# Reordering VectorE's and ScalarE's work in the first chunks of a transformer layer, and four extra products on TensorE at the start

## What was changed

VectorE's program of a chunk is put in another order: `norm(c + 3)` goes from the front of the body to behind the output addition, and so behind `copy_products` and `choose`; the row sums of the last group go from ahead of the first chunk's split to behind the third chunk's choice; the second chunk's split goes ahead of the first output addition; and the inverse roots of the last group go from ahead of the fourth chunk's copies to behind the second output addition, ahead of the fourth chunk's split. ScalarE's sixteen late squares are spread otherwise: none in chunk 0, five between the relus of chunk 1 (two, one and two), eleven at its end. The second chunk's queries and keys swap their PSUM banks, so that its first product waits for nothing and its second for the copy of the first queries. Before its first real work TensorE multiplies a tile of ones by itself four times.

```diff
-            warm = tmp("warm", [P, 2])
+            warm = tmp("warm", [P, P])
+            warmed = tmp("warmed", [P, 1])
...
-                nc.vector.memset(warm[:, 0:1], 1.0).then_inc(s_warm, 1)
+                nc.vector.memset(warm[:, :], 1.0).then_inc(s_warm, 1)
...
+            def run_up(pe):
+
+                pe.wait_ge(s_warm, 1)
+                for _ in range(4):
+                    nc.tensor.matmul(psum[:, 7, :].rearrange("p (n w) -> p n w", n=CT), warm[:, :],
+                                     warm[:, :].unsqueeze(1).to_broadcast([P, CT, P]), start=True, stop=True)
...
-    LATE_SQUARES = {(0, 2, 0): range(2 * NT, 2 * NT + 2), (1, 0, 0): range(2 * NT + 12, 2 * NT + 14),
-                    (1, 0, 1): range(2 * NT + 14, TILES)}
+    LATE_SQUARES = {(1, 0): range(2 * NT, 2 * NT + 2), (1, 1): range(2 * NT + 2, 2 * NT + 3),
+                    (1, 2): range(2 * NT + 3, 2 * NT + 5), (1, 4): range(2 * NT + 5, TILES)}
...
-        return FIRST_QK_BANKS[j] if c == 0 else QK_BANKS[j]
+        return FIRST_QK_BANKS[j] if c == 0 else QK_BANKS[1 - j] if c == 1 else QK_BANKS[j]
...
-            if c == 1:
-                pe.wait_ge(qk_copied, 1)
-            elif c >= 2:
+            if c >= 2:
                 pe.wait_ge(vx_copied, (c - 1) * CT + (CT if c == 2 else 3))
             for j, w in enumerate((wq, wk)):
+                if c == 1 and j == 1:
+                    pe.wait_ge(qk_copied, 1)
...
                 if c == 1 and n == 3:
-                    pe.wait_ge(qk_copied, 3)
+                    pe.wait_ge(qk_copied, 4)
...
+        norms.run_up(pe)
         norms.wait_front(pe)
...
-                    if (c, f, k) in LATE_SQUARES:
-                        norms.square(act, 3, LATE_SQUARES[c, f, k])
+                    if k == 0 and (c, f) in LATE_SQUARES:
+                        norms.square(act, 3, LATE_SQUARES[c, f])
...
                     gate(c + 1)
+                    if (c, 1) in LATE_SQUARES:
+                        norms.square(act, 3, LATE_SQUARES[c, 1])
...
-            if c == 0:
-                norms.square(act, 3, range(2 * NT + 2, 2 * NT + 12))
+            if (c, NF) in LATE_SQUARES:
+                norms.square(act, 3, LATE_SQUARES[c, NF])
...
         gate_sum(0, 0)
-        norms.row_sums(dve, 3)
-        norms.means(dve, 3)
         split_qk(0, 0)
...
-            if c + 3 < CHUNKS and c != 1:
-                norm(c + 3, 1 - par)
             if c + 1 < CHUNKS:
                 gate_sum(c + 1, 1 - par)
-            if c == 1:
-                norms.rsqrt(dve, 3)
-                norm(c + 3, 1 - par)
             if c + 2 < CHUNKS:
                 copy_products(c + 2, par)
                 choose(c + 2, par)
+            if c == 0:
+                norms.row_sums(dve, 3)
+                norms.means(dve, 3)
+                split_qk(1, 1)
             if c + 1 < CHUNKS:
                 add_output(dve, c, par)
-            if c == 0:
-                split_qk(1, 1)
+            if c == 1:
+                norms.rsqrt(dve, 3)
+            if c + 3 < CHUNKS:
+                norm(c + 3, 1 - par)
             if c + 3 < CHUNKS:
                 split_qk(c + 2, par)
```

More of the change, by code:

```diff
@@ L308, in start_scalar @@
                 act.wait_ge(s_warm, 1)
-                nc.scalar.activation(warm[:, 1:2], warm[:, 0:1], ACT.Sqrt)
+                nc.scalar.activation(warmed[:, :], warm[:, 0:1], ACT.Sqrt)
                 square(act, 0)
@@ L317, in load_exp @@
                 act.wait_ge(s_root, 3)
-                nc.scalar.activation(warm[:, 1:2], warm[:, 0:1], ACT.Exp)
+                nc.scalar.activation(warmed[:, :], warm[:, 0:1], ACT.Exp)
+            def run_up(pe):
[3 more added lines that the diff above has]
+                                     warm[:, :].unsqueeze(1).to_broadcast([P, CT, P]), start=True, stop=True)
             norms = Steps()
+            norms.run_up = run_up
             norms.load_exp = load_exp
```

## What the kernel has to compute

```python
# x: (4, 1024, 128) f32; 16 heads of 8; 8 experts of rank 16, top 2, feed-forward width 512
xn = (x - mean(x)) / sqrt(var(x) + 1e-5)
# attention with the ALiBi bias
q, k, v = split(xn @ W_qkv + b_qkv)
scores = q @ k.T / sqrt(8) + slope[h] * minimum(s - t, 0)
attn = softmax(scores) @ v @ W_proj + b_proj
# experts: shared weights wi, wo, and a low-rank part for each expert
gates = softmax(xn @ gate_w.T + gate_b); top_v, top_i = top_k(gates, 2)
for e in range(8):
    gate = (top_i == e).sum(-1) * top_v.sum(-1)
    h = relu(xn @ wi.T + bi + (xn @ lora_A[e].T) @ lora_B[e].T)
    ffn += gate * (h @ wo.T + bo)
out = x + attn + ffn
```

## Where the time went without the edit

| what | value |
|---|---|
| median of three runs | 840.66 us |
| the profiled execution, its own time | 840.92 us |
| its span in the profile | 839.1 us |
| busy: TensorE, VectorE, ScalarE, GpSimd | 97%, 92%, 73%, 38% |
| TensorE in the chain that ended last | 91% |
| waits of TensorE between 80 and 230 us, all together | 2.4 us |
| a subtraction of the split (L986), from the timeline | 0.69 us at 50.45 us, 1.66 us at 54.02 us |
| the fifth chunk's norm (L239 x4), from the timeline | 66.38 us, lasting 2.06 us |
| the inverse roots of the last group (L199 to L215), from the timeline | 61.74 us to 66.3 us |

### Its profile

How to read it: one execution, slowest core, us unless ns; L and a number is a source line. 1 busy time by engine, 2 the same in 40 slices (tenths; PEclk the granted TensorE clock), 3 DMA queues, 4 the chain that set the end, 5 groups by cost and what they waited for, 6 DMA issues and landing times.

```text
span 839.1 us, 24647 instructions
## 1 busy us (share of the span) xinstructions
PE 810.2 (97%) x8492; PEld 361.4 (43%) x8492; DVE 768.1 (92%) x1473; ACT 616.0 (73%) x808; POOL 321.4 (38%) x542
## 2 busy tenths in 40 slices
PE   5888999999999999999999999999999999999998
PEld 3445565444444434434344434344444343444445
DVE  6988785898999999999999999999999999999933
ACT  6663555336788788788888787887888788787884
POOL 1443555343333334333333334334333333343341
PEclk9999999999999999999999999999999999999999
DMA  6238433020111111111111111111111111112002
GB/s 178 66 98 198 112 92 83 2 75 2 42 42 42 43 44 46 56 52 43 45 40 40 40 40 40 40 40 40 40 40 41 41 40 48 53 46 54 3 27 77
DMA packets 42037, 46.02 MB, mean 55 GB/s; under 512 B 7516, under 2 KB 30812, under 8 KB 41992
## 3 DMA queue, kind: packets, MB, share of 16 engines
q1 hardware_dynamic: 41992, 45.43, 19.8%
HBM read 30.33 MB, written 14.68 MB: 54 GB/s over the span
## 4 chain that ended last, share of the span: by engine, by line
PE 91%; DVE 4%; issue 1%; ACT 1%; DMA 1%; SPq 1%; POOL 0%; DVEq 0%; POOLq 0%; ACTq 0%
PE psum L1346 34%; PE psum L450 21%; PE psum L1314 17%; PE psum L800 3%; PE psum L779 3%; PE psum L771 2%; PE psum L765 2%; PE psum L739 1%; PE psum L722 1%; PE psum L1382 1%; DVE res L980 1%; PE psum L1357 1%; SPq L1118 1%; PE psum L528 1%; PE psum L749 1%
## 5 line engine op out<-in xcount | busy, mean ns | idle before, releaser
L487 DVE TENSOR_REDUCE negmax<-psum 128x1 f32<-128x512 f32 x976 | 589.9, 683 | 7.4 <-PE psum L450 7.3
L1456 ACT ACTIVATE probs<-psum 128x1024 f32<-128x1024 f32 x512 | 497.2, 1022 | 120.6 <-PE psum L1314 120.3
L1277 POOL TENSOR_TENSOR probs<-probs,factor 128x256 f32<-128x256 f32 x256 | 187.1, 731 | 382.6 <-ACT probs L1456 382.5
L1346 PE MATMUL psum<-probs,v_stage 128*32 128x256 f32 x4096 | 324.3, 391 | 1.0 <-issue 0.6
L450 PE MATMUL psum<-k_stage,q_stage 63*128 63x128 bf16 (+7 forms) x1792 | 245.2, 289 | 1.6 <-DVE negmax L472 0.6
L1314 PE MATMUL psum<-q_stage,k_stage 63*128 63x128 bf16 (+7 forms) x1792 | 217.2, 287 | 2.4 <-issue 1.4
L450 PEld LDWEIGHTS psum<-k_stage,q_stage 63*128 63x128 bf16 (+1 forms) x1792 | 110.9, 94 | 154.3 <-issue 94.7
L1346 PEld LDWEIGHTS psum<-probs,v_stage 128*32 128x32 f32 x4096 | 82.0, 108 | 117.0 <-issue 109.9
L1314 PEld LDWEIGHTS psum<-q_stage,k_stage 63*128 63x128 bf16 (+1 forms) x1792 | 80.9, 94 | 113.4 <-ACT probs L1456 88.2
L681 POOL TENSOR_TENSOR hid<-relu 128x512 f32<-128x512 f32 x32 | 42.5, 1343 | 72.3 <-ACT relu L921 71.9
L913 ACT ACTIVATE relu<-psum,bcol 128x512 f32<-128x512 f32 x32 | 22.0, 687 | 58.9 <-PE psum L771 58.9
(11 more groups left out here) (99 smaller groups left out, 460.0 us busy)
## 6 DMA issues: line engine op xcount, KB each, us to landing
k_stage<-k_parts SPq DMA_DIRECT2D x64, 192.0 KB
q_parts<-parts SPq DMA_DIRECT2D x48, 128.0 KB, 2.4
k_parts<-parts SPq DMA_DIRECT2D x48, 128.0 KB, 2.4
q_stage<-q_parts SPq DMA_DIRECT2D x64, 96.0 KB
factor<-in_factors SPq DMA_DIRECT2D x32, 128.0 KB, 2.5
k_stage<-in_k_rows SPq DMA_DIRECT2D x64, 48.0 KB
out<-acc SPq DMA_DIRECT2D x8, 256.0 KB, 2.3
q_stage<-in_const_rows SPq DMA_DIRECT2D x64, 6.0 KB
```

Source lines behind the costliest of these rows:

```text
L487: nc.vector.tensor_reduce(negmax[:, slot_of(v), j, a, h:h + 1], psum[:, bank, :], AX_X, ALU.max, negate=True).then_inc(half_used, 1)
L1277: nc.gpsimd.tensor_tensor(tile, tile, factor[:, slot], ALU.mult).then_inc(d_ready, 1)
L1346: ins = nc.tensor.matmul(y_ps[g:g + VP, cols], v_stage[:, slot, i, a, :], probs[:, (2 * i + c) % PROBS, a, cols], start=(i == 0 and begins ...
L1456: nc.scalar.activation(probs[:, n % PROBS], psum[:, bank:bank + 2, :], ACT.Exp).then_inc(e_ready, 1)
```

## On the chip

The kernel needs nearly the same time, 0.48% less.

The kernel after takes 837.4 us (median of 19 runs, 834.39 to 839.97) against 841.35 us before (838.75 to 842.83): a ratio of 0.9952, 95% interval 0.9943 to 0.9962. It is faster by 0.48%, 4.0 us, a third of the 12 us that were forecast, and it lies above the forecast range of 823.5 to 835 us. The spans of the profiled executions are 836.4 and 839.1 us.

The account below looks back on a forecast made before the run. TensorE was taken to set the pace in the first 75 us. Waits and low clock gave 13.3 us, the start 1 us, less 2 us for late copies: about 12 us off 840.7, so 828.5 us, between 823.5 and 835.

Parts of the forecast that it names:

- which engine sets the pace: First 75 us: TensorE was said to set the pace, its idle stretches being waits on ScalarE and VectorE.
- what TensorE is ahead by behind this stretch reaches the end: After the first 75 us TensorE runs nearly without a gap, so what it gains early should reach the end.
- ScalarE's squares and the late row sums: Second expert: squares waiting for row sums or ahead of relus hold TensorE 1.90 and 2.71 us, plus 1.8 us low clock.
- the waits on VectorE's copies: Value products: late copies by VectorE hold TensorE 1.58 and 3.72 us, plus 1.6 us lost at the output product.
- what VectorE's longer queue costs: Between third and fourth choice: about 12 us of VectorE work makes the fourth chunk's copies late; 2 us taken off.
- the prediction's other terms: Gains before the 2 us deduction: 13.3 us for TensorE's waits and low clock, 1 us for the first products.
- the strongest way to the other side: Splits slowed beside GpSimd, fourth copies 5 us late, relus and roots late: about 845 us; 0.03 for slower.
- the start: Four products before the first real work at most halve the first value products, 3.89 us; 1 us counted.
- the low clock: TensorE's slower rate after long gaps, granted clock 0.57 in 52 to 56 us; also claimed for the first value products.
- One reading of the prediction: In 52 to 56 us, four products were said to take about 3.7 us instead of 1.9, some 1.8 us lost.

## Review

### Why the prediction was too large

**What sets the measured outcome.** The change gains 4.0 us (ratio 0.9952) and not 12 because VectorE, with GpSimd at work beside it, cannot finish its steps in time in either order. A norm or split step that meets a GpSimd operation takes 0.7 to 1.1 us longer than alone: the fourth chunk's norm took 4.72 us where it takes 1.11 beside an idle GpSimd. With the change's program for VectorE untouched, and GpSimd's operations in two chunks cut to a few columns (the rest of those results left out), the kernel took 829.45 us (ratio 0.9862), 7.6 us less than the change by the ratios.

**Wrong: which engine sets the pace.** The prediction said that TensorE sets it in the first 75 us, and added up TensorE's waits. The chain of work that ended last, followed back from TensorE's last instruction by what released each piece (start, length, engine), says otherwise, first in the kernel before and then in the change:

```profile
15.18 1.73 PE psum L722 x4
...
66.38 2.06 DVE xn L239 x4
68.71 0.21 DVE xa L972
68.96 0.71 PE psum L739 x2
```
```profile
61.95 0.46 PE psum L748 x2
...
84.62 1.05 PE psum L748 x2
```

Before the change TensorE is not in the chain between 16.9 and 69.0 us; some 31 of the last 50 us of that stretch are VectorE's, and the waits on ScalarE's squares are not in it. In the change the chain is VectorE's from 19 to 84.6 us, but for 5.4 us of TensorE from 57.0 us on and short pauses between instructions. With GpSimd light in both chunks the chain is TensorE's from 47.2 us on. So where GpSimd is busy, a wait of TensorE that is taken away in this stretch mostly comes back as a wait for VectorE. The two timelines of VectorE suggest where the 4.0 us come from: before, it stood idle for 2.9 us ahead of the first output addition (the line below, from its waits), and the new order fills that time. No run tests this.

```profile
DVE acc L1105 <- POOL acc L661: 2.9, 1, 2.9
```

**Right: what TensorE is ahead by behind this stretch reaches the end.** It was 3.7 us ahead at the sixth chunk's transposes and at the attention stage, and the kernel is 4.0 us faster.

**Right in mechanism: ScalarE's squares and the late row sums.** TensorE's waits on them, 1.90 and 2.71 us with 1.8 us of low clock behind the second, fell to 0.89 and 0.15 us with no slow stretch. In time this shows where VectorE does not hold the pace, and there it makes up most of the gain: with GpSimd light in both, the new order is 5.2 us faster than the old (ratios 0.9862 and 0.9924), and 4.5 us (0.9870) without the four products at the start.

**Wrong: the waits on VectorE's copies as a matter of order.** The prediction counted 1.6 + 3.7 us of waits and 1.6 us of low clock as caused by work standing in the wrong place. The old order with GpSimd light in the second and third chunks no longer has the 3.72 us wait, though norm and roots still stand ahead of the copies, and that kernel took 834.47 us (0.9924, 6.4 us under the kernel before). The earlier wait of 1.58 us was only halved by the change; its share in the cause stays open, since GpSimd's work there was not touched in any run. The place of the norm decides only which product of TensorE waits: with the norm moved ahead again, beside a busy GpSimd, the wait of 3.67 us on the norm became one of 3.92 us on the copies, and the time stayed at 837.46 us. The roots were not moved by themselves in any run.

**Wrong in size: what VectorE's longer queue costs.** The prediction took off 2 us for row sums, two splits, an output addition and a norm between two choices. The traces show 8.9 us: 3.67 us at the fourth chunk's transposes with 1.5 us of slow work behind it, and 1.96 us at the fifth chunk's values with 1.8 us behind it. This term makes up most of the miss. Added to the 3.7 us of lead that is left, it gives 12.6 us, where the prediction's other terms come to 14.3; the 1.7 us between them are less than what is left of the old waits (0.89, 0.83 and 0.15 us) and two small new ones (0.51 and 0.42 us at 18.44 and 23.93 us). With GpSimd light the lead was 12.5 us. The mechanism had been named, as the strongest way to the other side, and given too little weight. A row for it was there: in the kernel before, a split step of 0.69 us took 1.66 us beside GpSimd. In the change, seven operations of GpSimd, each of 1.06 us or more, lie nearly back to back from 47.5 to 56.9 us, in just the stretch into which the norm was put.

**Half right: the start.** The four products nearly halve the time of the first value products (2.05 us instead of 3.89); the profile's granted clock is 1.00 from 8 to 16 us in both kernels, so only the durations show the slower rate that the prediction called the low clock. Of this 1 us was counted; without the products the kernel took 837.89 us (0.9960, 0.9945 to 0.9975), which can't be told from the change. TensorE was 1.5 us ahead at the first output product, and waited it off for VectorE.

**One reading of the prediction is off without harm.** It had four products take about 3.7 us instead of 1.9 at the low clock. The rows are four records of two products, and they take 3.5 us (52.49 to 56.01) instead of 1.7; the loss of 1.8 us is right.

```profile
52.49 2.07 PE L779 MATMUL psum<-maskedT,wb 128*128 128x512 f32 x2 [0.16 <-ACT relu L913]
54.35 1.82 PE L765 MATMUL psum<-xnT,wi 128*128 128x512 f32 x2
56.01 1.02 PE L771 MATMUL psum<-maskedT,wb 128*128 128x512 f32 x2
```

**The path to the other side**, up to 845 us, did not come to its end: the two gaps and the low clock came, the third chunk's relus did not wait behind the eleven squares (the last square ended at 69.1 us, in time for the relu at 69.16 us), and the roots were not late.

### What to carry to other kernels

Before the waits of the busiest engine are added up, look whether it is in the chain of work that ended last over that stretch. TensorE was busy 97% of the whole span here, and yet not in the chain from 16.9 to 69.0 us.

A gap on TensorE that ends on a VectorE step has two possible causes, the place of the step and its length. Before an order is changed, lay GpSimd's timeline under VectorE's over the stretch to which the work is to move, and count each norm, cast or two-input step there that meets a GpSimd operation at about 1 us more than it takes alone (0.7 to 1.1 us in this kernel, with GpSimd operations of 128x512); the free length (0.34 us for a norm step here) is right only where GpSimd is idle. If the sum does not fit in the time that TensorE takes for a chunk, a new order may only move the gap, as both orders tried here did; less work on GpSimd took it away. GpSimd's work put elsewhere in time was not tried.

### What the runs showed of the hardware that was not expected

- VectorE's steps beside a GpSimd operation take some 0.7 to 1.1 us more than alone, whatever their own length: a norm step (f32, SBUF to SBUF) takes up to 1.30 us instead of 0.34, a cast of 512 columns 1.39 instead of 0.43, a subtraction of two SBUF tiles 1.65 instead of 0.69. Not held up, in the trace of the change, were the output addition with one operand in PSUM (1.11 us for four beside a GpSimd operation) and, in the choice, a reduction of one SBUF tile (0.19 us at 65.24 us), while the comparison behind it with two SBUF operands lasted 0.93 us, to about the end of the GpSimd operation of 65.02 to 66.35 us.
- A wait of 1.96 us was followed by a granted clock of 0.61 in the next 4 us (with TensorE at either 1.2 or 2.4 GHz), and in the change with GpSimd light in the second chunk a wait of 1.97 us at the same work by a granted clock of 1.00: the output product behind it took 3.73 us, against 4.88 us in the change. So the price of a gap of this length can be nothing or nearly the gap once more. The Trainium skill's page "TensorE: Matmul & The Clock Gate", section "What's actually happening", names these two levels for an idle and a busy engine; these two gaps show that the same idle time can end at either.
